# A rank-64 projection whose matmuls alternate between the two column halves of TensorE's array

### What does this kernel compute?

```python
xn = layernorm(x)                                   # x: (8, 4096, 2048), float32
state = butterfly(xn @ W_b_rank @ W_b_state)        # 2048 -> 64 -> 256, linear over the states
s = state @ W_c_rank @ W_c_model + D_vec * xn       # 256 -> 64 -> 2048
# x_q, w_q: int8 by row maximum, of xn and weight (2048 x 2048)
g = silu((x_q @ w_q.T) * x_scale * w_scale + bias)
out = x + s * g
```

### What was edited?

The 16 matmuls of `z2` write alternately to PSUM partitions 0 to 63 and 64 to 127, by the parity of their tile; each half accumulates eight of them, and each half's last matmul counts up the semaphore. The eviction moves 128 partitions. The rows of `wcm16` are loaded twice, to partitions 0 to 63 and 64 to 127, and `z3` contracts over 128 rows, which adds the two partial sums.

```diff
-        wcm16 = sb("wcm16", [64, D], F16)
-        z2sb = sb("z2sb", [64, 2, 128], F16)
+        wcm16 = sb("wcm16", [128, D], F16)
+        z2sb = sb("z2sb", [128, 2, 128], F16)
...
             def z2evict(c):
-                scalar.wait_ge(p_z2, c + 1)
+                scalar.wait_ge(p_z2, 2 * c + 2)
...
-                scalar.activation(out=z2sb[:, c % 2, :], in_=zps[0:64, 0:128] if c else ffnps[0:64, 1024:1152],
+                scalar.activation(out=z2sb[:, c % 2, :], in_=zps[:, 0:128] if c else ffnps[:, 1024:1152],
...
             def rnd(c):
-                vector.wait_ge(p_z2, c + 1)
+                vector.wait_ge(p_z2, 2 * c + 2)
...
                 for t in range(NT):
-                    mm = tensor.matmul(zps[0:64, 0:128] if c else ffnps[0:64, 1024:1152],
+                    h = 64 * (t % 2)
+                    mm = tensor.matmul(zps[h:h + 64, 0:128] if c else ffnps[h:h + 64, 1024:1152],
                                        wbr2[:, t, :], xT[:, c % NX, t, :],
-                                       start=(t == 0), stop=(t == NT - 1))
-                    if t == NT - 1:
+                                       start=(t < 2), stop=(t >= NT - 2))
+                    if t >= NT - 2:
                         mm.then_inc(p_z2, 1)
...
-            tensor.wait_ge(wcm_ld, 16)
+            tensor.wait_ge(wcm_ld, 32)
...
-            gpsimd.dma_start(out=wcm16[:], in_=wcm_h).then_inc(wcm_ld, 16)
+            gpsimd.dma_start(out=wcm16[0:64, :], in_=wcm_h).then_inc(wcm_ld, 16)
+            gpsimd.dma_start(out=wcm16[64:128, :], in_=wcm_h).then_inc(wcm_ld, 16)
```

### Where does the old version spend its time?

The page is one execution under the profiler, slowest core; times in us unless marked ns, Lnnn a source line. Parts: engine busy times, 40 slices in busy tenths (PEclk is TensorE's granted clock), DMA queues, the critical chain, the costliest instruction groups (busy, mean ns, idle before and its releaser), DMA issues.

```text
span 642.4 us, 8622 instructions; the slowest of 8 cores (637.9 to 642.4 us)
## 1 busy us (share of the span) xinstructions
PE 560.0 (87%) x3008; PEld 272.5 (42%) x3008; DVE 489.2 (76%) x534; ACT 376.6 (59%) x334; POOL 62.6 (10%) x88
## 2 busy tenths in 40 slices
PE   0236494699999999999999999999999999999991
PEld 0135363444444444444444444444444444444440
DVE  0676969588888888888888788888888888888652
ACT  0277648866666666666666666666666666666321
POOL 2010100011111111111111011111111111101000
PEclk9985576699999999999999999999999999999996
DMA  8738693256566566566566566566566566533411
GB/s 254 196 131 230 184 309 130 65 139 163 168 159 175 164 166 165 166 168 165 163 167 166 155 178 166 164 164 165 165 163 164 165 162 166 165 97 100 99 64 67
DMA packets 80684, 102.15 MB, mean 159 GB/s; under 512 B 70274, under 2 KB 70338, under 8 KB 70402
## 3 DMA queue, kind: packets, MB, share of 16 engines
q1 hardware_dynamic: 71168, 50.34, 35.1%
q0 software_dynamic: 7056, 50.61, 21.3%
q10 hardware_dynamic: 2418, 0.66, 0.5%
HBM read 51.53 MB, written 33.55 MB: 132 GB/s over the span
## 4 chain that ended last, share of the span: by engine, by line
PE 83%; DVE 8%; DMA 3%; issue 3%; ACT 1%; DVEq 0%; ACTq 0%; POOLq 0%
PE ffnps L504 70%; PE zps L482 5%; PE zps L493 5%; DVE wstat L318 4%; DMA wcrS<-Wcr 3%; PE tps L472 2%; DVE stats L340 1%; DVE wq L329 1%; DVE wT L335 1%; PE ffnps L525 1%; DVE ub L397 0%; ACT zs L235 0%; ACT wq L195 0%; DVE wbsB L309 0%; DVE wbsA L309 0%
## 5 line engine op out<-in xcount | busy, mean ns | idle before, releaser
L504 PE MATMUL ffnps<-wT,xT 128*128 128x512 f16 x2048 | 455.5, 381 | 0.0
L504 PEld LDWEIGHTS ffnps<-wT,xT 128*128 128x128 f16 x2048 | 195.9, 98 | 244.8 <-issue 16.6
L235 ACT ACTIVATE zs<-zps,stats 128x1024 f16<-128x1024 f32 x64 | 67.8, 1111 | 184.9 <-PE zps L493 184.9
L376 DVE SCALAR_TENSOR_TENSOR y<-ffnps,stats,brep 128x1024 f16<-128x1024 f32 x64 | 82.0, 1281 | 37.8 <-PE ffnps L504 37.8
L340 DVE TENSOR_REDUCE stats<-q 128x1 f32<-128x2048 f32 x32 | 72.8, 2276 | 8.9 <-ACT q L213 8.9
L397 DVE TENSOR_TENSOR ub<-zs,ub 128x2048 f32<-128x2048 f16 x32 | 73.4, 2292 | 3.7 <-DVE zs L394 0.5
L241 ACT ACTIVATE y<-y 128x2048 f16<-128x2048 f16 x32 | 61.1, 1909 | 11.8 <-DVE y L376 11.8
L213 ACT ACTIVATE q<-ub,stats 128x2048 f32<-128x2048 f32 x32 | 64.1, 2002 | 3.0
L220 ACT ACTIVATE xn<-v,stats 128x2048 f16<-128x2048 f16 x32 | 63.6, 1987 | 0.0
L210 ACT ACTIVATE q<-ub 128x2048 f32<-128x2048 f32 x32 | 61.1, 1909 | 0.1
L472 PE MATMUL tps<-ident,wq 128*128 128x128 f16 x256 | 27.9, 297 | 36.9 <-DVE wq L329 36.7
(11 more groups left out here) (63 smaller groups left out, 216.6 us busy)
## 6 DMA issues: line engine op xcount, KB each, us to landing
ub<-u SPq DMA_DIRECT2D x32, 1024.0 KB, 7.9
out<-ub POOLq DMA_DIRECT2D x32, 1024.0 KB, 4.4
stg<-Wff POOLq DMA_DIRECT2D x16, 1024.0 KB, 7.4
wbrS<-Wbr ACTq DMA_DIRECT2D x1, 512.0 KB, 25.3
xT<-v SPq DMA_TRANSPOSE x32, 4.7
wcm<-Wcm POOLq DMA_DIRECT2D x1, 256.0 KB, 17.9
wbsA<-Wbs ACTq DMA_DIRECT2D x1, 64.0 KB, 12.2
wcrS<-Wcr ACTq DMA_DIRECT2D x1, 64.0 KB, 18.4
```

The lines of the kernel that those rows point to most:

```text
L235: scalar.activation(out=zs[:, c % 2, h * 1024:(h + 1) * 1024], in_=zps[:, h * 1024:(h + 1) * 1024], func=ACT.Identity, scale=st(c, XS)).th ...
L376: vector.scalar_tensor_tensor(out=y16[:, c % 2, h * 1024:(h + 1) * 1024], in0=ffnps[:, h * 1024:(h + 1) * 1024], scalar=st(c, XS), in1=bre ...
L504: mm = tensor.matmul(ffnps[:, og * 512:(og + 1) * 512], xT[:, c % NX, t, :], wT[:, t, og * 512:(og + 1) * 512], start=(t == 0), stop=(t == ...
```

### How long did it take before?

| quantity | value |
|---|---|
| time, median of 3 runs | 643.79 us (643.13 to 644.28) |
| profiled execution, its own time | 643.99 us |
| span of its slowest core (core 5) | 642.4 us |
| spans of the 8 cores | 637.9 to 642.4 us |
| mean granted TensorE clock, slowest core | 0.937 |
| granted clock from 150 to 600 us | 1.00 |
| TensorE busy | 560.0 us (87%) |
| TensorE busy from 150 to 300 us | 150.00 of 150 us |
| VectorE busy from 150 to 300 us | 122.70 of 150 us |
| ScalarE busy from 150 to 300 us | 95.48 of 150 us |
| DMA traffic in the first two of 40 slices | 254 and 196 GB/s |
| transposing DMA `xT<-v`, issue to landing, median | 4.7 us |

### What was expected?

TensorE was taken as the bound. Per chunk, 0.44 us from the first factor plus a third of the second's 0.09 us gave 0.47 us, x 31 chunks = 14.6 us less; forecast 629.5 us, range 624 to 641.

### What happened to the run time?

Faster: a run takes 3.1% less time than it did.

The changed kernel took 623.81 us (median of 4 runs, 622.66 to 623.84), against 643.46 us before (median of 4, 642.42 to 644.28). The ratio is 0.9691, with a 95% interval of 0.9672 to 0.9710: 19.65 us faster. This is just under the predicted range of 624 to 641 us.

The account below looks back on a forecast made before the run.

Parts of the forecast that it names:

- TensorE sets the pace, and nothing else takes over: Steady loop: TensorE never idles, 16.00 us per chunk; the next transpose has 3.9 us spare, VectorE is busy 123 of 150 us.
- Sixteen steps become eight, and the first factor goes from 1.01 to about 0.57 us: First small factor (`z2`): matmuls on the two array halves run at once, 0.44 us plus 0.13, saving 0.44 us per chunk.
- The second factor may lose its 0.09 us, of which a third counts: Second factor (`z3`): contracting over 128 rows like the large product, it may lose its 0.09 us beyond the column rate.
- The cost at the edges comes from the change of array shape: Both small groups: about 0.1 us each beyond the column rate (0.13 and 0.09), put down to array shape changing at their edges.
- The second copy of the factor reaches the path little: Start of the kernel: 256 KB more to load costs 1.0 to 1.3 us of bandwidth, little of it reaching the path.
- the 0.13 us beyond the column rate: First factor: time its 16 matmuls take above the 0.876 us for 2,048 columns, expected to remain after the change.

### Why the prediction had the direction and the mechanism right, and one term too small

The main cause of the 19.65 us is that two matmuls of the first small factor, on the two column halves of the array, run at the same time: in the trace they now start in pairs, within a slice of 20 ns. With the alternation between the halves alone, and the second factor left at 64 rows (which leaves out the odd tiles' half of the sum), the kernel took 629.85 us against 643.47: 13.6 us, or 0.44 us in each of 31 chunks. The rest comes from the second factor, whose matmuls now have the array shape of their neighbours. With that alone, and the first factor in one half, the kernel took 637.56 us: 5.9 us.

- *TensorE sets the pace, and nothing else takes over.* Right. It was busy 150.00 of 150 us in the steady loop before, and 149.78 to 150.00 after (it waited once, for 0.2 us, for the transposing DMA); the 20.1 us of busy time that it lost match the 20.2 us that the span lost, and VectorE, at up to 128 of 150 us, held up nothing.
- *Sixteen steps become eight, and the first factor goes from 1.01 to about 0.57 us.* Right, mechanism and size: it advances 0.57 us. With the 16 matmuls alternating between two sums in the same half of the array the kernel gained nothing (643.58 us), so it is the other half that does the work.
- *The second factor may lose its 0.09 us, of which a third counts.* This is the step that failed: the term was mis-sized. The third was an allowance without a reason from the rows. The term was put at 0.03 us per chunk and measured 0.20 us. Of that, 0.11 us is the group itself (0.97 to 0.86), and 0.09 us the half of the large product ahead of it (7.01 to 6.92). The prediction looked for the cost of a change of shape only between the group's own first matmul and the start of the next group; the other edge lay in the time of the group ahead, hidden in 7.01 us that were taken as plain column time. Counted in full, the sum would have been 0.64 x 31 = 19.8 us, or 643.8 - 19.8 = 624.0 us, against 623.81 measured. The 5.3 us left out are nearly all of the distance from the forecast of 629.5 us, and why the time fell just below the range.
- *The cost at the edges comes from the change of array shape.* Argued then, and shown since: with the first factor's weights padded with zeros to 128 columns, and no overlap, its own edges went as well (1.01 to 0.90 us, and 7.01 to 6.92 ahead of it; period 15.78 us). In these groups the weight loads start 0.2 us ahead of the first matmul; across a change of shape they wait for it. The Trainium skill states on its page "TensorEngine Tiling (Array Packing)", Tiling Modes, Key Properties, that changing the tiling mode, and not just the tile, drains TensorE. The trace agrees in that a group that changes the shape and back costs about 0.20 us; that the array runs empty meanwhile is not shown by it.
- *The second copy of the factor reaches the path little.* Right: the first matmul of the second factor began at 118.61 us on the slowest core, against 118.89 before (115.9 to 118.6 us over the 8 cores, against 115.2 to 118.9), so no delay is to be seen. The forecast of 629.5 us lies 0.3 us above what the sum alone gives, 643.8 - 14.6 = 629.2 us; no term was named for that.

The section Overview, Theoretical Speedup of the same page of the Trainium skill promises up to 2x for matmuls of at most 64 weight columns. Here the group went from 1.01 to 0.57 us, 1.8x; without the 0.13 us beyond the column rate, it would be 0.88 to 0.44, just 2x.

What stays open: the first factor still has the 128*64 shape and its edges still cost something, up to the 0.20 us that padding it took away. No kernel was run that has both the overlap and the shape of the neighbours. The runs with eight or four tiles in a row on one half, and those with two sums in one half or with padded weights, were single ones; their verdicts rest on the advance of the groups in the trace.

### What carries over to other kernels?

Where TensorE is the bound and a matmul has 64 weight columns, as here, spread its contraction over the two column halves, and let a consumer that contracts over 128 rows add the partial sums; here that consumer's group did not grow but fell, from 0.97 to 0.86 us. Count the array shapes in the loop: a short group of another shape costs time at both of its edges, about 0.2 us per group here, and one of them shows only as a slightly long group ahead of it. To find it, compare the advance of the same group ahead of different neighbours, and look whether the weight loads start before or with the first matmul.

### What did the runs show of the hardware that was not expected?

- The halves need not alternate matmul by matmul. With four tiles to one half, then four to the other, the first factor advanced 0.59 us, strictly alternating 0.57 us, with eight and eight 0.82 us, and on one half 1.01 us. A matmul can thus start ahead of earlier ones on the other half: in fours, the 12th matmul of the program was the 15th to start, in all 256 groups of the trace; in eights, the 8th was the 11th. How many can be passed is not shown beyond that. The Trainium skill, "TensorE: Matmul & The Clock Gate", Part 3, The mechanism, holds that matmuls start and end strictly in program order. Strict order would let only three pairs overlap in fours: 13 steps of 0.055 us, as the trace has them on one half, and 0.13 us at the edges, an estimate of 0.85 us. The trace shows another order and 0.59 us, and the measurement decides.
- Padding weights from 64 to 128 columns with zeros, twice the columns to load, made the group faster (1.01 to 0.90 us).
- At the lower clock the overlap saved more at first, and about two thirds of it was given back. TensorE had waited 2.7 to 2.8 us ahead of the first factor of the second chunk, and there the granted clock was 0.50 (1.2 GHz) in both traces: that factor advanced 1.00 us (122.30 to 123.30) in place of 1.81 (122.69 to 124.50). But the half of the large product behind it took 8.99 in place of 8.47 us. The clock rose to 1.00 (2.4 GHz) within the same microsecond in both traces, 127 to 128 us, so the half that began 1.2 us earlier had more of its work at the lower clock (mean 0.76 in place of 0.82).
